# Gate and up of two token blocks as one 2x2 block product with seven products

## What was changed

x is seen as a 2x2 matrix of blocks: the token blocks by the two halves of its 512 columns. The weights of gate and up are the other 2x2 matrix: the two halves of the 512 by gate and up. For chunks 1 to 10, seven block products of sums of these blocks (Winograd's form) take the place of eight. The sums of x are made once by GpSimd (`mix_x`), those of the weights for each chunk (`mix_w`), and all are split into hi and lo. ScalarE and VectorE form the common sums of the products between the matmuls (`base_head`, `u2`, `u4`, `u7`, `up0`, `g1`, `up1`). Chunk 0 is computed in the plain way for both blocks. The activations of both blocks stay in SBUF, so that the gate and up weights are loaded and split once. When all eleven chunks are done, a second phase computes `td` and `down` of block 0, then of the first 256 tokens of block 1 (with all of its `td`, and the router of block 0 in between), then of the last 256 tokens (with the router of the first 256). Its buffers lie where those of the first phase were. The router of the last 256 tokens comes last.

```diff
...
+            sp.wait_ge(t_done, 2 * MATS)
+            load_wd(0)
+            load_wd(1)
+            for j in range(3, FC):
+                load_w(j)
+
+            sp.wait_ge(up1_done, LAST)
+            sp.wait_ge(w_lo_mix, LAST)
+            sp.wait_ge(b_lo, FC)
+            load_ad(0, 0)
+            load_ad(1, 0)
+            for j in range(2, FC):
+                load_wd(j)
+            sp.wait_ge(act0_lo, FC)
+            sp.dma_start(x_again[0], x_t[:, :, 0:BT]).then_inc(x_again_loaded[0], 16)
+            sp.dma_start(x_again[1], x_t[:, :, BT:2 * BT]).then_inc(x_again_loaded[1], 16)
+            sp.wait_ge(act1_lo, FC)
+            for k in range(2):
...
+            def mix_w(j):
+
+                pool.wait_ge(w_loaded[j % 2], 16 * fills(j))
+                if j >= 2:
+                    pool.wait_ge(w_lo_mix, j - 1)
+                src = w_raw[j % 2]
+                nc.gpsimd.tensor_tensor(w_mix[:, 0:512], src[:, 512:1024], src[:, 256:768], ALU.subtract).then_inc(mix_step, 1)
+                pool.wait_ge(mix_step, 2 * j - 1)
+                nc.gpsimd.tensor_tensor(w_mix[:, 512:768], src[:, 768:1024], w_mix[:, 0:256], ALU.subtract).then_inc(mix_step, 1)
+                pool.wait_ge(mix_step, 2 * j)
+                nc.gpsimd.tensor_tensor(w_mix[:, 768:1024], src[:, 0:256], w_mix[:, 512:768], ALU.subtract).then_inc(w_mixed, 1)
+
+            def mix_x():
+                for c in range(HC):
+                    pool.wait_ge(x1_loaded[c], 16)
+                x0, x1 = x_raw
+                nc.gpsimd.tensor_tensor(s_raw[S1], x1[:, 0:2, :], x1[:, 2:4, :], ALU.add).then_inc(s_made, 1)
+                for c in range(HC):
+                    pool.wait_ge(first_loaded[c], 32)
+                pool.wait_ge(s_made, 1)
+                nc.gpsimd.tensor_tensor(s_raw[S2], s_raw[S1], x0[:, 0:2, :], ALU.subtract).then_inc(s_made, 1)
+                pool.wait_ge(agu_lo, GB)
+                nc.gpsimd.tensor_tensor(s_raw[S3], x0[:, 0:2, :], x1[:, 0:2, :], ALU.subtract).then_inc(s_made, 1)
+                pool.wait_ge(s_made, 2)
+                nc.gpsimd.tensor_tensor(s_raw[S4], x0[:, 2:4, :], s_raw[S2], ALU.subtract).then_inc(s_made, 1)
+
...
+            def base_head(j):
+                act.wait_ge(p_one, j)
+                if j == 1:
+                    act.wait_ge(t_lo, 4)
+                else:
+                    act.wait_ge(gate1_made, j - 1)
+                act_copy(base_sum[:, :], four(j)[0][:, :]).then_inc(base_made, 1)
+
...
+            for j in range(1, FC):
+                base_head(j)
+                if j < LAST:
+                    w_head_raw(j + 1)
+                    w_head_mix(j + 1)
+                    b_head(j + 1)
+                    silu0(j)
+                    silu1(j)
+                else:
+                    wd_head(0)
+                    act0_head(0)
+                    act.wait_ge(up1_done, LAST)
+                    act.wait_ge(w_lo_mix, LAST)
+                    act.wait_ge(b_lo, FC)
+                    wd_head(1)
+                    act0_head(1)
+                    silu0(j)
+                    ad_head(0)
+                    silu1(j)
+
+            act.wait_ge(up1_done, FC)
...
+            for j in range(FC):
+                ad_head(j + 1)
+                act1_head(j)
+                if j + 2 < FC:
+                    wd_head(j + 2)
+                    act0_head(j + 2)
+                if j == FC // 2:
+                    bd_head(0)
+            t_head(4)
+            copy_down(0)
+            bd_head(1)
+            act.wait_ge(ebias_loaded, 32)
+            act_copy(ebias_hi[:, :], ebias).then_inc(ebias_hi_done, 1)
+            for n in range(FC + 1, FC + 5):
+                ad_head(n)
+            router_exp(0)
+            for n in range(FC + 5, FC + 8):
+                ad_head(n)
+            wt_head(0)
+            for n in range(FC + 8, 2 * FC):
+                ad_head(n)
+            copy_wsum(0)
+            t_head(5)
+            copy_down(1)
+            router_exp(1)
+            wt_head(1)
+            copy_wsum(1)
+            copy_down(2)
+            router_exp(2)
+            wt_head(2)
+            copy_wsum(2)
...
+            def u2(j):
+                dve.wait_ge(base_made, j)
+                dve.wait_ge(p_six, j)
+                nc.vector.tensor_tensor(base_sum[:, :], four(j)[1][:, :], base_sum[:, :], ALU.add).then_inc(u2_made, 1)
+
+            def u4(j):
+                dve.wait_ge(p_five, j)
+                dve.wait_ge(u2_made, j)
+                nc.vector.tensor_tensor(act_f[1][:, j, :], four(j)[2][:, :], base_sum[:, :], ALU.add).then_inc(u4_made, 1)
+
+            def u7(j):
+                dve.wait_ge(p_seven, j)
+                dve.wait_ge(u4_made, j)
+                nc.vector.tensor_tensor(act_f[1][:, j, :], four(j)[3][:, :], act_f[1][:, j, :], ALU.add).then_inc(u7_made, 1)
+
+            def up0(j):
+                dve.wait_ge(up0_done, j + 1)
+                nc.vector.tensor_tensor(act_f[0][:, j, :], four(j)[2][:, :], base_sum[:, :], ALU.add).then_inc(up0_made, 1)
+
+            def mul0(j):
+                dve.wait_ge(silu0_done, j + 1)
+                if j:
+                    dve.wait_ge(up0_made, j)
+                    src = act_f[0][:, j, :]
+                else:
+                    dve.wait_ge(up0_done, 1)
+                    src = U0[:, :]
+                nc.vector.tensor_tensor(act_f[0][:, j, :], src, silu[:, :], ALU.mult).then_inc(mul0_done, 1)
+
+            def g1(j):
...
+            def up1(j):
+                dve.wait_ge(up1_done, j + 1)
+                dve.wait_ge(u7_made, j)
+                nc.vector.tensor_tensor(act_f[1][:, j, :], four(j)[1][:, :], act_f[1][:, j, :], ALU.add).then_inc(up1_made, 1)
+
+            def mul1(j):
+                dve.wait_ge(silu1_done, j + 1)
+                if j:
+                    dve.wait_ge(up1_made, j)
+                    src = act_f[1][:, j, :]
+                else:
...
+            for j in range(1, FC):
+                if j > 1:
+                    mul1(j - 1)
+                u2(j)
+                if j == 1:
+                    mul1(0)
+                u4(j)
+                u7(j)
+                if j < LAST:
+                    w_rest_raw(j + 1)
+                    w_rest_mix(j + 1)
+                    b_rest(j + 1)
+                else:
+                    wd_rest(0)
+                    act0_rest(0)
+                    wd_rest(1)
+                    act0_rest(1)
+                up0(j)
+                mul0(j)
+                if j == LAST:
+                    ad_rest(0)
+                g1(j)
+                up1(j)
+            mul1(LAST)
+
+            for j in range(FC):
+                ad_rest(j + 1)
+                act1_rest(j)
+                if j + 2 < FC:
+                    wd_rest(j + 2)
+                    act0_rest(j + 2)
+                if j == FC // 2:
+                    bd_rest(0)
+            t_split(4)
+            copy_down(0)
+            bd_rest(1)
+            dve.wait_ge(ebias_hi_done, 1)
+            sub(ebias_lo[:, :], ebias, ebias_hi[:, :]).then_inc(ebias_lo_done, 1)
+            for n in range(FC + 1, FC + 4):
+                ad_rest(n)
+            top_eight(0)
+            ad_rest(FC + 4)
+            softmax(0)
+            for n in range(FC + 5, FC + 8):
+                ad_rest(n)
+            wt_rest(0)
+            for n in range(FC + 8, 2 * FC):
+                ad_rest(n)
+            t_split(5)
+            mix_first(0)
+            mix_first(1)
+            copy_down(1)
+            mix_first(2)
+            mix_first(3)
...
+            def lora(j, blk, m, out, fresh=False):
+
                 for g in range(GB):
                     cols = slice(g * GT, (g + 1) * GT)
+                    at = slice(blk * BT + g * GT, blk * BT + (g + 1) * GT)
+                    last = three(out[:, cols], both(b_s[j % 2], ALLP, blk * GB + g, slice(m * P, (m + 1) * P)),
+                                 both(t_s[m], ALLP, at), start=(fresh and g == 0), stop=(g == GB - 1))
+                return last
...
+            def product(j, left, right, out, start=True):
+                for c in range(2):
+                    at = right * HALF + c * P
+                    last = three(out[:, :], both(w_s[j % 2], ALLP, slice(at, at + P)), both(x_op, ALLP, left, c, ALLP),
+                                 start=(start and c == 0))
+                return last
+
+            def chunk(j):
+                a, b, c, d = four(j)
+                pe.wait_ge(w_lo_raw, j)
+                if j >= 2:
+                    pe.wait_ge(silu0_done, j - 1)
+                product(j, A11, B11, a).then_inc(p_one, 1)
+                pe.wait_ge(w_lo_mix, j)
+                if j == 1:
+                    pe.wait_ge(s_lo, 2)
+                if j == 2:
+                    pe.wait_ge(mul0_done, 1)
+                if j > 2:
+                    pe.wait_ge(up1_made, j - 2)
```

(280 more changed lines are left out.)

1101 lines of the change are left out of this document (531 added, 570 removed).

## The computation

```python
# x: 32 sequences x 32 tokens x 512 (1024 tokens); F = 1376; rank 16; one adapter per sequence
gate = x @ W_gate.T + 0.5 * (x @ A_gate[a].T) @ B_gate[a].T
up   = x @ W_up.T   + 0.5 * (x @ A_up[a].T)   @ B_up[a].T
act  = silu(gate) * up
down = act @ W_down.T + 0.5 * (act @ A_down[a].T) @ B_down[a].T

logits = down @ router_weight.T + router_bias          # 64 experts
topk_w, topk_idx = top_k(softmax(logits), 8)
w_dense = topk_w scattered to the 64 experts
out = x + down * topk_w.sum() + w_dense @ expert_bias
```

## Baseline

| | before |
|---|---|
| median of 3 runs | 284.61 us (283.32 to 284.69) |
| the profiled execution's own time | 285.93 us |
| its span | 283.9 us |
| PE busy | 270.4 us (95%), 1458 matmuls |
| VectorE (DVE) busy | 137.6 us (48%) |
| ScalarE (ACT) busy | 107.1 us (38%) |
| GpSimd (POOL) busy | 75.3 us (27%) |
| chain that ended last | PE 87%, issue 4%, DMA 3% |
| HBM read, written | 32.87 MB, 2.10 MB |

### One profiled run, no edit

The page is one execution under the profiler, slowest core; times in us unless marked ns, Lnnn a source line. Parts: engine busy times, 40 slices in busy tenths (PEclk is TensorE's granted clock), DMA queues, the critical chain, the costliest instruction groups (busy, mean ns, idle before and its releaser), DMA issues.

```text
span 283.9 us, 4112 instructions
## 1 busy us (share of the span) xinstructions
PE 270.4 (95%) x1458; PEld 233.3 (82%) x1458; DVE 137.6 (48%) x227; ACT 107.1 (38%) x178; POOL 75.3 (27%) x96
## 2 busy tenths in 40 slices
PE   6879999999999999999999998999999999999973
PEld 4558998888888888888989886888888888888962
DVE  1427568744345245146456769653452442422364
ACT  4335268344144135233345543341352342321520
POOL 2567223121220220520020379712202200000011
PEclk9959999999999999999999999999999999999995
DMA  5998543744434344840030321413313426000004
GB/s 178 332 361 222 199 148 115 234 151 127 145 126 124 134 142 145 295 153 21 0 121 29 129 68 64 148 49 138 124 53 118 129 62 215 0 0 1 2 0 148
DMA packets 14366, 35.13 MB, mean 124 GB/s; under 512 B 2418, under 2 KB 7154, under 8 KB 14354
## 3 DMA queue, kind: packets, MB, share of 16 engines
q1 hardware_dynamic: 11490, 26.75, 28.0%
q0 software_dynamic: 2864, 8.22, 10.0%
HBM read 32.87 MB, written 2.10 MB: 123 GB/s over the span
## 4 chain that ended last, share of the span: by engine, by line
PE 87%; issue 4%; DMA 3%; SPq 2%; DVE 1%; ACT 1%; POOL 1%; POOLq 0%; DVEq 0%
PE down_ps L760 10%; PE down_ps L761 9%; PE down_ps L762 9%; PE up_ps L761 8%; PE up_ps L760 8%; PE gate_ps L762 8%; PE up_ps L762 8%; PE gate_ps L761 8%; PE gate_ps L760 8%; DMA w_raw<-w_in 3%; PE td_ps L762 3%; PE td_ps L761 3%; PE td_ps L760 3%; PE aux_ps L896 1%; POOL down L360 1%
## 5 line engine op out<-in xcount | busy, mean ns | idle before, releaser
L568 DVE TENSOR_TENSOR w_lo<-w_raw,w_hi 128x512 fp32r<-128x512 f32 (+2 forms) x47 | 44.5, 947 | 50.8 <-ACT ad_hi L398 35.5
L398 ACT ACTIVATE w_hi<-w_raw 128x512 fp32r<-128x512 f32 (+2 forms) x47 | 37.4, 796 | 42.9 <-PE down_ps L762 33.0
L347 POOL DMA_INDIRECT b_raw<-b_tab,idx x44 | 43.1, 980 | 24.6 <-POOL idx L343 14.6
L398 ACT ACTIVATE act_hi<-act_f 128x512 fp32r<-128x512 f32 x22 | 13.9, 631 | 69.3 <-DVE act_f L665 69.3
L665 DVE TENSOR_TENSOR act_f<-up_ps,silu 128x512 f32<-128x512 f32 x20 | 13.8, 690 | 46.6 <-issue 39.9
L760 PE MATMUL down_ps<-act_hi,w_hi 128*128 128x512 f32 x88 | 34.5, 392 | 0.0
L761 PE MATMUL down_ps<-act_lo,w_hi 128*128 128x512 f32 x88 | 34.5, 392 | 0.0
L762 PE MATMUL down_ps<-act_hi,w_lo 128*128 128x512 f32 x88 | 34.2, 389 | 0.0
L760 PE MATMUL gate_ps<-x_hi,w_hi 128*128 128x512 f32 x80 | 31.5, 393 | 1.3 <-DVE w_lo L568 1.3
L343 POOL TENSOR_TENSOR idx<-idx,two_chunks 128x2 int32<-128x2 int32 x18 | 4.2, 232 | 103.6 <-DVE b_lo L568 103.6
L760 PE MATMUL up_ps<-x_hi,w_hi 128*128 128x512 f32 x80 | 31.4, 392 | 0.0
(11 more groups left out here) (150 smaller groups left out, 553.2 us busy)
## 6 DMA issues: line engine op xcount, KB each, us to landing
w_raw<-w_in SPq DMA_DIRECT2D x19, 768.0 KB, 4.3
a_raw<-a_tab SPq DMA_DIRECT2D x23, 152.0 KB, 2.8
x_raw<-x_t SPq DMA_DIRECT2D x2, 1024.0 KB, 7.2
a_raw<-a_tab POOLq DMA_DIRECT2D x9, 152.0 KB, 5.0
x_raw<-x_t SPq DMA_DIRECT2D x4, 256.0 KB, 3.4
w_raw<-w_in SPq DMA_DIRECT2D x2, 512.0 KB, 8.0
out_t<-x_raw SPq DMA_DIRECT2D x2, 512.0 KB, 6.9
out_t<-down SPq DMA_DIRECT2D x4, 256.0 KB, 2.2
```

Source lines behind the costliest of these rows:

```text
L347: pool.indirect_dma_start(b_raw[st.slot][:, g, :], None, b_tab[:, :], bass.IndirectOffsetOnAxis(ap=at[:, g:g + 1], axis=0)).then_inc(b_loa ...
L398: return nc.scalar.activation(dst, src, ACT.Copy)
L568: return nc.vector.tensor_tensor(dst, src, raw(head), ALU.subtract)
```

## Timing with the edit

Run time went up by 4.0%.

The changed kernel takes 295.44 us (median of 4 runs, 294.20 to 295.61) against 284.06 us before: 1.040 times as long, 95% interval 1.037 to 1.044. The profiled execution took 294.20 us, with a span of 292.5 us; before it was 285.93 and 283.9.

What follows compares the result with a forecast made beforehand. TensorE was taken to bound the kernel, with time going by columns streamed. The terms -13.8 + 1.3 + 1.5 + 2 + 2 - 4 were summed to -11 us, giving 273.6 us, range 268.5 to 281.

Steps and rivals of the forecast that it cites:

- the arithmetic: Chunks 1 to 10: 42 matmuls instead of 48 remove 13.8 us; block 1's down in 256-column matmuls adds 1.3 us.
- The feared way to slower: Ten chunks: GpSimd's sums slow VectorE past 12.5 us, each chunk 1.5 us longer, 288 us; chance of slower 0.06.
- the main step: Start: GpSimd's four input sums, some 3.5 us each, may hold up the first chunk by 1 to 2 us.
- GpSimd beside VectorE: Ten chunks: GpSimd's sums slowing VectorE beside them, its 10 us passing 12.5, each chunk 1.5 us longer.
- The wait at the turn from block 0 to block 1: Down of block 0 to block 1: copies and splits (about 4 us) outlast a 2.2 us step; 2 us lost.
- The stretch behind the last down matmul: Tail, 19.5 us before: only the last quarter of the tokens has its router there; 4 us back.
- the second router part: Last phase: GpSimd's scaling and adding holds up this router part by about 2 us.

Runs made afterwards that it cites:

- Both queue changes: Changed kernel with the A tables in four large loads (fixed order) and down weights 2 and 3 issued before block 1's td tables: 284.80 us, ratio 1.003.

## Afterwards

### Why the prediction was wrong

The forecast was 273.6 us; the kernel took 295.44. The cause of the slowdown is how TensorE is fed at the start, where it ends some 18 us behind its work (before the change some 7), and at the turn between the two phases, where it loses another 7. With the adapter tables in large loads in fixed order (so without the gathering by sequence), two down weights issued before the second half of the `td` tables, and GpSimd's sums of x left out, as many matmuls of the same shapes took 272.95 us. That this is close to the forecast does not confirm it: that kernel leaves out work that the forecast counted.

**Right: the arithmetic.** Sixty matmuls of 512 columns at 0.23 us were to come off, with the ten chunks at 12.5 us each and no gap, VectorE fitting in narrowly. The ten chunks took 126.2 us at full clock with TensorE busy throughout, and VectorE was busy for 10.0 us of each, as forecast. TensorE's busy time fell by only 9.0 us, not 12.5 (13.8 less 1.3), in part because more of it ran at half clock. The feared way to slower, VectorE outrunning 12.5 us in every chunk, did not happen.

**Wrong, the main step: the start.** The forecast saw one cost there, GpSimd's sums holding up the first chunk by 1 to 2 us, and took for granted that the adapters' tables arrive. Before the change TensorE waited 1.3 and 3.2 us between its warm-up and steady work, and then worked 5.3 us at half clock: some 7 us lost (an estimate: the waits and half of the 5.3). It could run products of three chunks of block 0 around the arrival of the tables. The changed kernel has one chunk in their place, and its program puts the work on both blocks' tables ahead of the next: it waited 0.7, 8.2 and 4.2 us, ran at half clock after each of the two long gaps, and ended the start some 18 us behind its work. That is 11 us more than before, where the sum had 1.5. Large loads of the A tables alone took off 4.4 us (290.99). The loads are small in bytes (1 MB per block); what counts for block 1's is that one queue spends 1.1 us on each table. Whether another order of TensorE's work could fill the wait was not tried.

**Wrong: the turn.** The forecast had no cost at all for the start of the second phase, which lost 7.2 us. The second phase's buffers lie on the first's, so all its loads but two down weights begin together, and the down weight that the third step needs was issued behind sixteen tables. It landed at 184.4 us, when TensorE had stood for 2.3 us; with its splits done TensorE went on after 4.7 us, at half clock for the next 3.1. Moving two loads up in the queue took off 4.2 us (291.21). With the `td` tables in large loads on top of the other changes another 3.7 us went.

**Half right: GpSimd beside VectorE.** The forecast priced this contention per chunk, where it did no harm, and not at the start, where it did. Delaying the sums alone changed nothing (295.66), as the tables were late anyway. Once they were early, leaving the sums out was worth 8.2 us (284.80 to 276.62), while two splits fell from 6.7 to 2.4 us. 3.0 of the 8.2 us are TensorE's own busy time, which fell from 259.1 to 256.1 us: the gap behind which it ran at half clock was gone.

**Small terms.** The wait at the turn from block 0 to block 1 was forecast at 2 us and measured 1.3 + 0.6. The stretch behind the last down matmul was to be shorter by 4 us: it fell from 19.5 to 16.7 us, but the router matmuls of the first 256 tokens of block 1 moved ahead of it and cost some 3 us there, so nothing came back. The forecast counted the gain and not what it moved. In the last phase GpSimd was to hold up the second router part by 2 us; TensorE waited 0.9 us there, for a copy that VectorE made behind an addition waiting for GpSimd.

**The size.** Both queue changes together took off 10.6 us of the 11.4 us slowdown; that they gave more than 4.2 + 4.4 fits a turn that is waited for longer when the start is shorter, which the profile of the large A loads shows (8.5 us of waits for `td` tables against 7.3). So runs show where 22.5 us (295.44 - 272.95) went. How much of the sums' 8.2 us is the splits of the tables, and how much GpSimd's being free 11 us earlier for the weight sums, is not separated. Nor are the register loads and the number of issues, which the large loads take away together. All runs but the two that only moved loads or sums leave out the gathering of the tables by sequence; a kernel with the gathering that computes the sums elsewhere, or spreads its table loads over more queues, was not tried.

The Trainium skill, "SBUF — State Buffer", section "SBUF: two separate sides", says that VectorE and GpSimd share one pair of ports, locked for a whole instruction, and that a VectorE operation with two SBUF inputs needs it where GpSimd's operation reads SBUF. This case's traces agree: of the splits of x, which read two SBUF tensors, the three that met GpSimd's sums went from 0.69 to 2.9 us each, and each ended some 0.55 us after one of the sums did, as if it had waited for that whole instruction. The Trainium skill, "DMA: Bandwidth & Descriptors", section "Rules for kernel authors", says that spreading DMAs over several engines gives no bandwidth and only saves the sequencers' issue time. No run here changed how the loads are spread. The large loads, of the same bytes, took off 4.4 us by needing fewer issues and no register loads.

### What to carry to other kernels

When a change takes work away from a kernel that its matmuls bound, redo the timetable of the start and of every turn between stages: list what TensorE can do before each load, and count a queue by its instructions (here 1.1 us per table with its register loads), not by its bytes. A load that is needed soon must not stand in a queue behind sixteen that are not. If undoing one suspected cost changes nothing, it may lie behind another; undo both before dropping it.

### What the runs showed of the hardware that was not expected

A split of x beside one of GpSimd's sums in the changed kernel:

```profile
27.45 2.88 DVE L698 TENSOR_TENSOR x_op_lo<-act_f,x_op_hi 128x512 fp32r<-128x512 f32 x1
26.94 2.85 POOL L423 TENSOR_TENSOR act_f<-act_f,act_f 128x1024 f32<-128x1024 f32 x1
```

The split took 2.88 us in place of 0.69 and ended at 30.33 us, 0.54 us after the sum (29.79). In the chunks, too, only VectorE's operations with two SBUF inputs lengthened beside GpSimd's weight sums. Groups of VectorE by form: busy us, mean ns, idle before.

```profile
L769 DVE TENSOR_TENSOR act_f<-act_f,silu 128x512 f32<-128x512 f32 x10 | 11.1, 1108 | 1.4 <-DVE act_f L759 0.5
...
L759 DVE TENSOR_TENSOR act_f<-ps,base_sum 128x512 f32<-128x512 f32 x10 | 6.8, 679 | 1.1 <-PE ps L984 1.1
```

Both have 512 columns, and both run in the chunks while GpSimd forms weight sums (one at 60.3 us and the other at 61.0, for instance, with such sums from 59.3 to 61.8). The one that reads PSUM and SBUF stays at 0.68 us, the one that reads SBUF twice takes 1.11 us in the mean.

TensorE's granted clock was 0.50 from 21.4 to 26.1 us, after the gap of 8.2 us, and again for 3.3 us behind the gap of 4.2 us and 3.1 us behind that of 4.7 us. There 256-column matmuls followed one another at 0.21 us in place of 0.12: of the two levels of 1.2 and 2.4 GHz the lower. In the run without these gaps the mean over the run was 0.996, against 0.965.
